# A graph attention layer: masks built in place in a ring of eight, and the residual rows held by head instead of by block

## The chip, the cores and the metric

The kernel runs on one core of one Trainium2 chip. The metric is the device time of one execution in microseconds (us); a run is quoted by the median of its executions. The core's engines work side by side and meet through semaphores: TensorE (PE; its weight loads stand apart as PEld), VectorE (DVE), ScalarE (ACT), GpSimd (POOL) and SyncE (SP). On this kernel SP and POOL mostly issue DMAs. What the profile calls L794 is line 794 of the kernel before.

## The reference

One layer of graph attention with a residual, on 8192 nodes, 256 features and 4 heads of 64. `adj` is an 8192 x 8192 matrix of 0 and 1.

```python
h = jnp.maximum(_layernorm(x, axis=-1), 0.0)
h = (h @ W).reshape(n, HEADS, OUT_DIM)
e_src = jnp.einsum('nhd,hd->nh', h, a_src)
e_dst = jnp.einsum('nhd,hd->nh', h, a_dst)
scores = jax.nn.leaky_relu(e_src[:, None, :] + e_dst[None, :, :], negative_slope=0.2)
scores = jnp.where((adj > 0)[:, :, None], scores, -jnp.inf)
alpha = jax.nn.softmax(scores, axis=1)
out = x + jnp.einsum('ijh,jhd->ihd', alpha, h).reshape(n, 256)
```

The exponential of a leaky ReLU of a sum has two branches, and in each of them it is a product of a factor of row i and a factor of column j. So the attention becomes two masked sums for each head: over the neighbours j for which the sum is positive (the plus mask), and over the others (the minus mask). The factors of j are folded into the rows of h that TensorE sums, the factors of i are applied at the end.

## The kernel before, in words

A setup of some 280 us normalises x, projects it, transposes the first 1024 rows of `adj`, and writes the scaled rows of h with their comparison values to DRAM (`pack`). Then comes the main loop, of which the change is a part. The result rows are cut into 8 blocks of 1024 (`NI`, index `ib`), and each block is done for 4 heads, which gives 32 passes of one block and one head (index `g`; `odd` is its last bit). A pass is 4 batches (`tb`) of 8 tiles (`tt`); a tile is 256 columns j, two to a partition (`b`). The first batch of a pass is written out on its own, the other three are a loop (L200); two passes, an even and an odd one, make up the body of a loop (L195) that TensorE jumps back in after each odd pass.

For one tile the engines do this:

- SP has loaded the packed rows and comparison values of two tiles into one of four slots of `wslot` (L265). A slot is filled again when TensorE is done with its two tiles; that is 6 tiles before the new contents are used.
- ACT compares the row of sums against each column's value and writes bytes into `signs` (L398), one instruction of 128x1024 for each of the two columns of a partition. For tiles 3, 5 and 7 of a batch DVE does the second one (L610), so ACT has 13 of these instructions in a batch and DVE 3.
- DVE ands the signs with `adjT` and the column's bit pattern into the plus mask (L625), and shifts that into the minus mask (L633). Both are in `mask`, which has four buffers.
- TensorE uses the masks as fp8 weights and adds 32 matmuls of 130 columns to the sums in PSUM (L794). It signals `steps` at the end of the tile.

`signs` has two buffers (`NB8`), so ACT's comparison of tile t waits until DVE has masked tile t-2 (`plus_rdy`, L394). `mask` has four (`NC`), so the plus mask of tile t waits until TensorE is done with tile t-4 (`steps`, L622). ACT leaves the PSUM sums of the pass before (L416, six instructions) behind its comparison of tile 2 of the new pass; TensorE may only begin the new pass in a bank that has been emptied (L786, L787). DVE turns these sums into result rows in six steps (`epilogue`, L673 to L695) in the places of batch 1 of the next pass that `first and q == ...` names: between the masks of tiles 4 to 7.

During the first seven blocks DVE also converts the next block's raw `adj` (L480) and moves its transposes from PSUM to `adjT` (L486), twice a batch each, and TensorE transposes it (L730) behind tiles 1 and 5.

The residual: `osb` holds x of one whole block (8 KB in a partition). POOL loads it once for each block and stores the finished block (L312, L316), 1 MB each, in pieces of two whole rows, 2 KB in DRAM; the four epilogues of a block add into it (L695). During the setup the space of `mask` and `osb` serves for other things (`scr`, `osc`).

Of the kernel before, what the change touches and what calls it, by code (L numbers as in the profile page):

```python
# [17 lines left out]
def gat_kernel(nc: bass.Bass, x: bass.AP, adj: bass.AP, W: bass.AP, att: bass.AP, out: bass.AP):  # L18
# [26 lines left out]
    NC = 4  # L45
    NB8 = 2
# [21 lines left out]
    with ctx:  # L68
# [11 lines left out]
        signs = sb("signs", [P, NB8, 2 * F], u8)  # L80
        mask = sb("mask", [P, NC, 2, 2 * F], u8)
# [4 lines left out]
        osb = sb("osb", [P, IT, C], f32)  # L86
# [10 lines left out]
        scr = mask[:, :, :, :].rearrange("p a b c -> p (a b c)").bitcast(f32)  # L97
# [8 lines left out]
        osc = osb[:, :, :].rearrange("p a b -> p (a b)")  # L106
# [65 lines left out]
        fin, pseq, x_ok = sem("fin"), sem("pseq"), sem("x_ok")  # L172
# [113 lines left out]
        def _(pool):  # L286
# [24 lines left out]
            def load_x(ib):  # L311
                pool.dma_start(osb[:, :, :].rearrange("p (t b) c -> p t b c", b=2),  # L312
                               x_t[:, bass.ds(ib * (IT // 2), IT // 2), :, :]).then_inc(x_in, 16)

            def store_out(ib):
                pool.dma_start(out_t[:, bass.ds(ib * (IT // 2), IT // 2), :, :],  # L316
                               osb[:, :, :].rearrange("p (t b) c -> p t b c", b=2)).then_inc(o_st, 16)

            pool.memset(osb[:, :, :], 0.0).then_inc(x_ok, 1)
            pool.wait_ge(fin, 1)  # L320
            load_x(0)
            pool.wait_ge(x_in, 16)
            pool.sem_inc(x_ok, 1)
            with pool.Fori(1, NI) as ib:
                hold(pool, fin, ib * H + 1)
                store_out(ib - 1)
                hold(pool, o_st, ib * 16)
                load_x(ib)
                hold(pool, x_in, ib * 16 + 16)
                pool.sem_inc(x_ok, 1)  # L330
            pool.wait_ge(fin, NI * H + 1)
            store_out(NI - 1)
            pool.wait_ge(o_st, NI * 16)
# [3 lines left out]
        def _(act):  # L337
# [45 lines left out]
            def body(ib, prep):  # L383
# [3 lines left out]
                def at_body(odd, g, tb, first):  # L387
                    n = g * NB + tb
                    for tt in range(BT):
# [4 lines left out]
                        hold(act, plus_rdy, n * BT + (tt + 1))  # L394
                        cm = signs[:, tt % NB8, :].rearrange("p (f b) -> p f b", b=2)
# [30 lines left out]
        def _(dve):  # L426
# [175 lines left out]
            def body(ib, prep):  # L602
                def at_body(odd, g, tb, first):
                    n = g * NB + tb

                    def compare(tt):
# [3 lines left out]
                        dve.tensor_scalar(signs[:, tt % NB8, :].rearrange("p (f b) -> p f b", b=2)[:, :, 1],  # L610
# [3 lines left out]
                    def plus_mask(tt):  # L614
# [16 lines left out]
                    def minus_mask(tt):  # L631
                        dve.wait_ge(plus_rdy, n * BT + (tt + 1 + NB8))
                        dve.tensor_scalar(mask[:, tt % NC, 1, :].bitcast(u32), mask[:, tt % NC, 0, :].bitcast(u32),  # L633
                                          1, TWOS, ALU.logical_shift_right, ALU.bitwise_and).then_inc(masks_rdy, 1)

                    for q in range(BT // 2):
                        plus_mask(2 * q)
                        if first and q == 3:
                            epilogue(g, 2)
                        plus_mask(2 * q + 1)  # L640
                        if first and q == 3:
                            epilogue(g, 3)
                        minus_mask(2 * q)
                        if first and q == 3:
                            epilogue(g, 4)
# [6 lines left out]
                        if first and q == 2:  # L652
                            epilogue(g, 0)
                        if q < 3:
                            compare(2 * q + 3)
                        if first and q == 2:
                            epilogue(g, 1)
                        if first and q == 3:
                            epilogue(g, 5)
# [9 lines left out]
            def epilogue(g, step):  # L669
# [21 lines left out]
                if step == 5:  # L691
                    dve.wait_ge(num_rdy, g + 2)
                    dve.wait_ge(x_ok, (g + (H - 1)) // H + 1)
                    head = osb[:, :, :].rearrange("p r (h d) -> p r h d", h=H)[:, :, (g + (H - 1)) % H, :]
# [7 lines left out]
            for step in range(6):  # L702
                epilogue(NI * H, step)
# [120 lines left out]
```

## Time and profile before

| what | us |
|---|---|
| median of 3 runs (2465.01 to 2469.12) | 2466.59 |
| time of the profiled execution | 2473.66 |
| its span, first to last instruction | 2472.0 |
| PE busy, whole span | 2144.3 |
| DVE busy | 2045.5 |
| ACT busy | 1947.6 |
| POOL busy | 40.9 |

The span is what lies between the first and the last instruction of the profiled execution; the time of that execution is 1.66 us longer. Busy times are sums over the whole span. Three engines are busy for four fifths of it or more, so the sums alone do not say which of them sets the time: a tile needs all three in turn, and how much each may run ahead of the next is set by the buffers. In a view of idle time, `[1.25 <-ACT accs L416]` means that the engine stood idle for 1.25 us before this instruction and that the last thing to come in was the end of ACT's instruction of line 416.

### The profile page before, as it was taken

What the parts mean: (1) busy time and instruction counts of PE and PEld (TensorE: products, weight loads), DVE (VectorE), ACT (ScalarE), POOL (GpSimd) and SP (SyncE); (2) the same over time, 40 slices, a digit from 0 to 9 for tenths busy, and PEclk for the clock granted to TensorE, in tenths of its full rate; (3) what the DMA queues carried; (4) which work ended last, traced back from release to release, by engine and by line L of the source; (5) the groups of instructions that cost most, each with busy time, mean ns of one, the idle gap of its engine ahead of it and who ended that gap; (6) DMA issues with size and microseconds to landing.
All of it is one profiled execution on the core that took longest, in us unless ns stands there. A gap on an engine that the chain in (4) does not pass through costs nothing.

```text
span 2472.0 us, 96253 instructions
## 1 busy us (share of the span) xinstructions
PE 2144.3 (87%) x35416; PEld 2095.9 (85%) x35416; DVE 2045.5 (83%) x3451; ACT 1947.6 (79%) x2131; POOL 40.9 (2%) x62
## 2 busy tenths in 40 slices
PE   2750499999999999999999999999999999999997
PEld 1640499999999999989999899999999999999997
DVE  6678788888888888888888888888888888887676
ACT  1544688887888788888888888888888888889896
POOL 0002100000000000000000000000000000000000
PEclk9985699999999999999999999999999999999999
DMA  6865666667666666667666766666666766653222
GB/s 226 279 197 194 233 192 192 207 190 222 192 192 199 213 207 197 190 196 232 194 190 190 224 197 191 207 188 223 200 191 202 224 191 189 194 177 114 72 84 79
DMA packets 369591, 474.02 MB, mean 192 GB/s; under 512 B 17920, under 2 KB 282624, under 8 KB 369408
## 3 DMA queue, kind: packets, MB, share of 16 engines
q1 hardware_dynamic: 365056, 454.34, 58.4%
q0 software_dynamic: 4352, 16.78, 2.1%
q8 instruction: 171, 2.80, 0.5%
q14 instruction: 12, 0.10, 0.0%
HBM read 445.16 MB, written 25.89 MB: 191 GB/s over the span
## 4 chain that ended last, share of the span: by engine, by line
PE 42%; issue 16%; DVE 15%; ACT 14%; DMA 9%; DVEq 3%; ACTq 1%; SPq 0%; POOL 0%; POOLq 0%
PE acc L794 38%; ACT signs L398 11%; DMA wslot<-pack 8%; DVE mask L633 3%; DVE nat L480 3%; PE tp L730 2%; ACT accs L416 2%; DVE mask L625 2%; DVE accs L677 1%; PE acc L750 1%; DVE accs L673 1%; DVE signs L610 1%; DVE accs L682 1%; PE acc L737 1%; DVEq L625 1%
## 5 line engine op out<-in xcount | busy, mean ns | idle before, releaser
L398 ACT ACTIVATE signs<-srep,wslot 128x1024 int8<-128x1024 f32 x1664 | 1778.3, 1143 | 342.7 <-DVE mask L625 320.7
L794 PE MATMUL acc<-wslot,mask 128*128 128x130 f16 x32768 | 1977.3, 221 | 57.0 <-DVE mask L633 48.1
L794 PEld LDWEIGHTS acc<-wslot,mask 128*128 128x128 fp8e5 x32768 | 1920.8, 98 | 77.1 <-issue 75.4
L625 DVE SCALAR_TENSOR_TENSOR mask<-signs,wslot,adjT 128x512 uint32<-128x512 uint32 x1024 | 751.7, 749 | 342.3 <-ACT signs L398 253.1
L633 DVE TENSOR_SCALAR mask<-mask 128x512 uint32<-128x512 uint32 x1024 | 388.0, 419 | 0.0
L480 DVE TENSOR_SCALAR nat<-raw 128x2048 uint8<-128x2048 int32 x256 | 312.2, 1220 | 1.2 <-DMA raw<-in_adj_dram 1.2
L610 DVE TENSOR_SCALAR signs<-srep,wslot 128x1024 uint8<-128x1024 f32 x384 | 287.6, 749 | 0.0
L787 PE MATMUL acc<-zerob 128*128 128x1 bf16 x192 | 34.6, 180 | 185.7 <-ACT accs L416 149.0
L787 PEld LDWEIGHTS acc<-zerob 128*128 128x128 bf16 x192 | 22.1, 115 | 190.3 <-issue 190.1
L730 PE MATMUL tp<-identb,nat 128*128 128x128 bf16 x2048 | 156.3, 219 | 26.9 <-DVE nat L480 26.9
L486 DVE TENSOR_SCALAR adjT<-tp 128x1024 uint16 (+1 forms) x256 | 175.1, 684 | 0.2 <-PE tp L730 0.2
L730 PEld LDWEIGHTS tp<-identb,nat 128*128 128x128 bf16 x2048 | 124.5, 97 | 40.0 <-issue 37.7
L416 ACT ACTIVATE accs<-acc 128x390 f32<-128x390 f32 x198 | 71.7, 453 | 7.0 <-PE acc L794 7.0
L750 PE MATMUL acc<-osb,mask 128*128 128x264 f32 x256 | 69.6, 395 | 0.2 <-DVE mask L494 0.2
L353 ACT ACTIVATE adjT<-acc 128x256 f32 (+1 forms) x64 | 23.9, 374 | 52.1 <-PE acc L750 52.1
L494 DVE COPY mask<-acc 128x256 f32<-128x256 f32 x64 | 27.2, 425 | 38.8 <-PE acc L737 38.6
L750 PEld LDWEIGHTS acc<-osb,mask 128*128 128x128 f32 x256 | 44.7, 195 | 5.0 <-issue 0.6
L737 PE MATMUL acc<-ident,mask 128*128 128x128 f32 x128 | 25.4, 283 | 27.0 <-ACT mask L347 27.0
L575 DVE TENSOR_TENSOR mask<-adjT,accs 128x1024 f32 x32 | 39.1, 1223 | 9.8 <-ACT raw L380 5.2
L347 ACT ACTIVATE mask<-adjT,osb 128x256 f32 (+1 forms) x64 | 38.3, 601 | 11.0 <-issue 8.3
L673 DVE TENSOR_TENSOR accs<-accs 128x1040 f32<-128x1040 f32 x33 | 40.7, 1235 | 6.6 <-ACT accs L416 6.6
L380 ACT ACTIVATE raw<-mask 128x520 f16<-128x520 f32 x32 | 18.8, 638 | 30.7 <-DVE mask L581 30.7
(85 smaller groups left out, 301.0 us busy)
## 6 DMA issues: line engine op xcount, KB each, us to landing
raw<-in_adj_dram SPq DMA_DIRECT2D x516, 512.0 KB, 4.7
wslot<-pack SPq DMA_DIRECT2D x516, 265.0 KB, 3.1
srep<-srow SPq DMA_DIRECT2D x33, 512.0 KB, 5.0
pack<-wslot SPq DMA_DIRECT2D x16, 530.0 KB, 3.1
pack<-raw SPq DMA_DIRECT2D x16, 530.0 KB, 3.4
adjT<-in_x_dram SPq DMA_DIRECT2D x4, 2048.0 KB, 18.3
osb<-in_x_dram POOLq DMA_DIRECT2D x8, 1024.0 KB, 7.9
out_dram<-osb POOLq DMA_DIRECT2D x8, 1024.0 KB, 6.1
```

Of the source, the lines that this page charges most:

```text
L398: ins = act.activation(cm[:, :, b].bitcast(mybir.dt.int8), srep[:, odd, :], ACT.Identity, bias=kd[:, 2 * k + b:2 * k + b + 1], scale=HUGE)
L416: act.activation(accs[:, 3 * k:3 * k + m, :], acc[:, k, 0:m * GW].rearrange("p (a g) -> p a g", a=m), ACT.Copy).then_inc(out_rdy, 1)
L480: dve.tensor_scalar(nat[:, s, :, :], raw[:, s, :, :], 0.0, float(0x7C), ALU.is_gt, ALU.mult).then_inc(nat_rdy, 1)
L486: dve.tensor_scalar(adjT[:, (m2 // (NT // 2)) % 2, (m2 % (NT // 2)) * 2 + s, :].bitcast(u16), tp[:, s, :].bitcast(u16), 1, None, ALU.logic ...
L610: dve.tensor_scalar(signs[:, tt % NB8, :].rearrange("p (f b) -> p f b", b=2)[:, :, 1], srep[:, odd, :], wslot[:, s, XB:PKB].bitcast(f32)[: ...
L625: dve.scalar_tensor_tensor(out=mask[:, tt % NC, 0, :].bitcast(u32), in0=signs[:, tt % NB8, :].bitcast(u32), scalar=wslot[:, s, XB:PKB].bit ...
L633: dve.tensor_scalar(mask[:, tt % NC, 1, :].bitcast(u32), mask[:, tt % NC, 0, :].bitcast(u32), 1, TWOS, ALU.logical_shift_right, ALU.bitwis ...
L673: dve.tensor_tensor(accs[:, :, 0:G1], accs[:, :, 0:G1], accs[:, :, G1:GW], ALU.add).then_inc(added, 1)
L730: ins = pe.transpose(tp[:, s, i * P:(i + 1) * P], nat[:, s, i, :].bitcast(bf16), identb[:, :])
L750: ins = pe.matmul(acc[:, 2 + b, 0:WE], hnT[:, b, k * P:(k + 1) * P], wext[:, k, :], start=(k == 0), stop=(k == KC - 1))
L787: pe.matmul(acc[:, bank, 0:1], zerob[:, 0:P], zerob[:, 0:1], start=True, stop=False, skip_group_check=True)
L794: ins = pe.matmul(group(i), rows, wts[:, 2 * k + b, m, :], start=False, stop=False, skip_group_check=True)
```

## The change

The two buffers of `signs` and the four of `mask` become eight buffers of plus masks (`plus`, `NC` = 8) and four of minus masks (`minus`, `NM` = 4). ACT and DVE write the comparison's bytes into the plus buffer itself, and DVE masks them in place. So ACT's comparison of tile t no longer waits for DVE's mask of tile t-2, but for TensorE to be done with tile t-8; the same wait stands before DVE's own comparison. The plus mask waits for the comparisons alone, and the minus mask now carries the wait for TensorE's tile t-4.

`osb` now holds two heads of a block, 64 columns each, in two buffers of 2 KB in a partition. POOL loads x and stores the result for each of the 32 passes, in two DMAs of 128 KB each way (one for each `b`), in pieces of 64 values, 256 bytes in DRAM. The first load no longer waits for the first epilogue. The setup's scratch moves with the buffers: `scr` lies in `plus` and `osc` in `minus`, at the same sizes.

```diff
-    NC = 4
-    NB8 = 2
+    NC = 8
+    NM = 4
...
-        signs = sb("signs", [P, NB8, 2 * F], u8)
-        mask = sb("mask", [P, NC, 2, 2 * F], u8)
+        plus = sb("plus", [P, NC, 2 * F], u8)
+        minus = sb("minus", [P, NM, 2 * F], u8)
...
-        osb = sb("osb", [P, IT, C], f32)
+        osb = sb("osb", [P, 2, IT, D], f32)
...
+            def rows_of(t, g, b):
+                return t[:, bass.ds((g // H) * (IT // 2), IT // 2), b, bass.ds((g % H) * D, D)]
+
+            def load_x(g, buf):
+                for b in range(2):
+                    pool.dma_start(osb[:, buf, b::2, :], rows_of(x_t, g, b)).then_inc(x_in, 16)
+
+            def store_out(g, buf):
+                for b in range(2):
+                    pool.dma_start(rows_of(out_t, g, b), osb[:, buf, b::2, :]).then_inc(o_st, 16)
...
+            with pool.Fori(0, NI * H // 2 - 1) as gp:
+                for buf in range(2):
+                    g = gp * 2 + buf
+                    hold(pool, fin, g + 2)
+                    store_out(g, buf)
+                    hold(pool, o_st, g * 32 + 32)
+                    load_x(g + 2, buf)
...
-                        hold(act, plus_rdy, n * BT + (tt + 1))
-                        cm = signs[:, tt % NB8, :].rearrange("p (f b) -> p f b", b=2)
+                        hold(act, steps, n * BT + (tt + 1))
+                        cm = plus[:, tt % NC, :].rearrange("p (f b) -> p f b", b=2)
...
-                        dve.wait_ge(steps, n * BT + (tt + 1))
-                        dve.scalar_tensor_tensor(out=mask[:, tt % NC, 0, :].bitcast(u32),
-                                                 in0=signs[:, tt % NB8, :].bitcast(u32),
+                        masked = plus[:, tt % NC, :].bitcast(u32)
+                        dve.scalar_tensor_tensor(out=masked, in0=masked,
...
-                        dve.wait_ge(plus_rdy, n * BT + (tt + 1 + NB8))
-                        dve.tensor_scalar(mask[:, tt % NC, 1, :].bitcast(u32), mask[:, tt % NC, 0, :].bitcast(u32),
+                        dve.wait_ge(plus_rdy, n * BT + (tt + 1))
+                        dve.wait_ge(steps, n * BT + (tt + 1 + NC - NM))
+                        dve.tensor_scalar(minus[:, tt % NM, :].bitcast(u32), plus[:, tt % NC, :].bitcast(u32),
...
-            pe.sem_inc(plus_rdy, NB8)
```

How the program's instructions stand before and after, in two places. First ACT in the first batch of a pass: its comparisons of tile 2, and the start of the emptying of PSUM (`accs<-acc`). Before:

```order
L179 REGISTER_ALU [waits w_slot1]
L398 ACTIVATE signs<-srep,wslot 128x1024 [waits plus_rdy]
L398 ACTIVATE signs<-srep,wslot 128x1024
L409 REGISTER_ALU
L412 ISA [waits num_rdy]
L416 ACTIVATE accs<-acc 128x390 [waits bank_done]
```

Now:

```order
L179 REGISTER_ALU [waits w_slot1]
L408 ACTIVATE plus<-srep,wslot 128x1024 [waits steps]
L408 ACTIVATE plus<-srep,wslot 128x1024
L419 REGISTER_ALU
L422 ISA [waits num_rdy]
L426 ACTIVATE accs<-acc 128x390 [waits bank_done]
```

No instruction of ACT has moved; the wait of its comparisons has gone from DVE's signal (`plus_rdy`) to TensorE's (`steps`).

Second DVE at the start of a looped batch: the plus masks of tiles 0 and 1, then their minus masks. Before:

```order
L625 ISA [waits steps,cmp_act]
L625 SCALAR_TENSOR_TENSOR mask<-signs,wslot,adjT 128x512
L619 REGISTER_ALU
L625 ISA [waits steps,cmp_act]
L625 SCALAR_TENSOR_TENSOR mask<-signs,wslot,adjT 128x512
L632 REGISTER_ALU
L633 TENSOR_SCALAR mask<-mask 128x512 [waits plus_rdy]
```

Now:

```order
L636 ISA [waits cmp_act]
L636 SCALAR_TENSOR_TENSOR plus<-plus,wslot,adjT 128x512
L630 REGISTER_ALU
L636 ISA [waits cmp_act]
L636 SCALAR_TENSOR_TENSOR plus<-plus,wslot,adjT 128x512
L643 REGISTER_ALU [waits plus_rdy]
L644 TENSOR_SCALAR minus<-plus 128x512 [waits steps]
```

The arithmetic instructions stand in the same order; the wait for TensorE has gone from the plus mask to the minus mask behind it.

## Rows read from the trace of the kernel before

**Rows 1.** Waits, whole span: engine line waited for, us in total, times, longest.
```profile
ACT signs L398 <- DVE mask L625: 320.7, 267, 4.3
DVE mask L625 <- ACT signs L398: 253.1, 266, 9.7
```

**Rows 2.** Two windows: us; busy of PE, PEld, DVE, ACT, POOL; clock, DMA, GB/s.
```profile
305.13:321.23 16.10, 15.75 (x276) 15.61 (x274) 13.75 (x25) 13.87 (x15) 0.00 (x0) 1.00 0.71 220
373.81:389.39 15.58, 15.58 (x275) 15.58 (x273) 13.42 (x24) 13.34 (x13) 0.00 (x0) 1.00 0.67 207
```

**Rows 3.** Timeline of ACT and DVE, 310 to 317: start, us, what, [idle before].
```profile
310.72 1.41 DVE L625 SCALAR_TENSOR_TENSOR mask<-signs,wslot,adjT 128x512 uint32<-128x512 uint32 x2
311.59 7.39 ACT L398 ACTIVATE signs<-srep,wslot 128x1024 int8<-128x1024 f32 x7 [1.08 <-DVE mask L625]
...
316.07 0.75 DVE L625 SCALAR_TENSOR_TENSOR mask<-signs,wslot,adjT 128x512 uint32<-128x512 uint32 x1 [1.31 <-ACT signs L398]
```

**Rows 4.** Timeline of PE: the first and last small stall at a batch's start.
```profile
301.46 3.84 PE L794 MATMUL acc<-wslot,mask 128*128 128x130 f16 x64 [0.28 <-DVE mask L633]
...
2192.62 3.84 PE L794 MATMUL acc<-wslot,mask 128*128 128x130 f16 x64 [0.35 <-DVE mask L633]
```

**Rows 5.** The chain that ended last, 309 to 313: a refill of `wslot`.
```profile
309.71 2.76 DMA wslot<-pack
```

**Rows 6.** Timeline of ACT and PE around the starts of odd passes, and of pass 28.
```profile
343.77 6.35 ACT L398 ACTIVATE signs<-srep,wslot 128x1024 int8<-128x1024 f32 x6 [1.09 <-DVE mask L625]
350.02 2.17 ACT L416 ACTIVATE accs<-acc 128x390 f32<-128x390 f32 x6
350.64 0.16 PE L787 MATMUL acc<-zerob 128*128 128x1 bf16 x1 [1.25 <-ACT accs L416]
...
2209.62 0.16 PE L787 MATMUL acc<-zerob 128*128 128x1 bf16 x1 [1.25 <-ACT accs L416]
2242.70 29.54 PE L794 MATMUL acc<-wslot,mask 128*128 128x130 f16 x512 [1.27 <-DVE mask L633]
2272.07 0.17 PE L787 MATMUL acc<-zerob 128*128 128x1 bf16 x1
```

**Rows 7.** Timeline of DVE, ACT and PE around the starts of two even passes.
```profile
416.34 0.75 DVE L633 TENSOR_SCALAR mask<-mask 128x512 uint32<-128x512 uint32 x2
417.54 2.17 ACT L416 ACTIVATE accs<-acc 128x390 f32<-128x390 f32 x6
420.98 0.16 PE L787 MATMUL acc<-zerob 128*128 128x1 bf16 x1 [3.94 <-issue]
...
2336.43 0.16 PE L787 MATMUL acc<-zerob 128*128 128x1 bf16 x1 [3.80 <-DVE mask L633]
```

**Rows 8.** Timeline of DVE and PE: masks and stalls around tile 6 of odd passes.
```profile
353.43 0.75 DVE L625 SCALAR_TENSOR_TENSOR mask<-signs,wslot,adjT 128x512 uint32<-128x512 uint32 x1 [1.48 <-ACT signs L398]
364.86 9.12 PE L794 MATMUL acc<-wslot,mask 128*128 128x130 f16 x128 [1.93 <-DVE mask L633]
...
2156.33 3.83 PE L794 MATMUL acc<-wslot,mask 128*128 128x130 f16 x64 [1.52 <-DVE mask L633]
```

**Rows 9.** Timeline of PE in the last block: the first and last stall.
```profile
2222.55 3.84 PE L794 MATMUL acc<-wslot,mask 128*128 128x130 f16 x64 [1.24 <-DVE mask L633]
...
2414.80 35.39 PE L794 MATMUL acc<-wslot,mask 128*128 128x130 f16 x614 [0.19 <-DVE mask L633]
```

**Rows 10.** The page's DMA queues: packets, MB, share of 16 engines.
```profile
q1 hardware_dynamic: 365056, 454.34, 58.4%
q0 software_dynamic: 4352, 16.78, 2.1%
```

**Rows 11.** Timeline of ACT and PE after POOL's load of x at 583.
```profile
588.53 4.27 ACT L398 ACTIVATE signs<-srep,wslot 128x1024 int8<-128x1024 f32 x4 [1.86 <-DMA wslot<-pack]
...
594.50 3.83 PE L794 MATMUL acc<-wslot,mask 128*128 128x130 f16 x64 [1.23 <-DVE mask L633]
```

**Rows 12.** DMA issues by line: KB each, median us from issue to landing.
```profile
out_dram<-osb POOLq DMA_DIRECT2D x8, 1024.0 KB, 6.1
```

More of the change, by code:

```diff
@@ L96, in gat_kernel @@
             "p (r c) -> p r c", c=C)
-        scr = mask[:, :, :, :].rearrange("p a b c -> p (a b c)").bitcast(f32)
+        scr = plus[:, :, :].rearrange("p a b -> p (a b)").bitcast(f32)
         hn = scr[:, 0:2 * C].rearrange("p (b c) -> p b c", b=2)
@@ L105, in gat_kernel @@
         x32 = scr[:, 0:2 * 2 * 2 * CT * G1].rearrange("p (s m r g) -> p s m r g", s=2, m=2, g=G1)
-        osc = osb[:, :, :].rearrange("p a b -> p (a b)")
+        osc = minus[:, :, :].rearrange("p a b -> p (a b)").bitcast(f32)
         wext = osc[:, 0:KC * WE].rearrange("p (k c) -> p k c", k=KC)
@@ L308, in _ @@
             pool.wait_ge(coef_rdy, 2)
[L311 to L319, printed above, removed]
@@ L336, in _ @@
+            for g in range(NI * H - 2, NI * H):
+                pool.wait_ge(fin, g + 2)
+                store_out(g, g % 2)
+            pool.wait_ge(o_st, NI * H * 32)
         @block.scalar
@@ L638, in at_body @@
                         if first and q == 3:
-                            epilogue(g, 2)
+                            epilogue(g, odd, 2)
                         plus_mask(2 * q + 1)
                         if first and q == 3:
-                            epilogue(g, 3)
+                            epilogue(g, odd, 3)
                         minus_mask(2 * q)
                         if first and q == 3:
-                            epilogue(g, 4)
+                            epilogue(g, odd, 4)
                         minus_mask(2 * q + 1)
@@ L652, in at_body @@
                         if first and q == 2:
-                            epilogue(g, 0)
+                            epilogue(g, odd, 0)
                         if q < 3:
@@ L656, in at_body @@
                         if first and q == 2:
-                            epilogue(g, 1)
+                            epilogue(g, odd, 1)
                         if first and q == 3:
-                            epilogue(g, 5)
+                            epilogue(g, odd, 5)
                 def at_head(g, odd):
@@ L667, in _, with epilogue @@
             pm = accs[:, :, 0:G1].rearrange("p (r m) g -> p r m g", m=2)
-            def epilogue(g, step):
+            def epilogue(g, odd, step):
                 if step == 0:
@@ L692, in epilogue @@
                     dve.wait_ge(num_rdy, g + 2)
-                    dve.wait_ge(x_ok, (g + (H - 1)) // H + 1)
-                    head = osb[:, :, :].rearrange("p r (h d) -> p r h d", h=H)[:, :, (g + (H - 1)) % H, :]
+                    dve.wait_ge(x_ok[1 - odd], g // 2 + 1)
+                    head = osb[:, 1 - odd, :, :]
                     dve.tensor_tensor(head, head, num[:, :, :], ALU.add).then_inc(fin, 1)
@@ L702, in _ @@
             for step in range(6):
-                epilogue(NI * H, step)
+                epilogue(NI * H, 0, step)
         @block.tensor
@@ L776, in at_body @@
                     for tt in range(BT):
-                        s, k, sl = tt // SLOTT, tt % SLOTT, tt % NC
+                        s, k = tt // SLOTT, tt % SLOTT
+                        masks = plus[:, tt % NC, :], minus[:, tt % NM, :]
                         hold(pe, masks_rdy, n * BT + (tt + 1))
@@ L791, in at_body @@
                                     m = i % 2
-                                    mk = mask[:, sl, m, :].rearrange("p (f b) -> p f b", b=2)
+                                    mk = masks[m].rearrange("p (f b) -> p f b", b=2)
                                     rows = mk[:, (i // 2) * P:(i // 2 + 1) * P, b].bitcast(f8)
```

27 lines of the change are left out of this document (12 added, 15 removed).

## The prediction

> **What bounds the kernel now.** I read the waits first, then a passage of the timeline batch by batch, then the starts of the passes, because the busy sums alone leave PE, DVE and ACT close together. The waits show a pair that waits for each other: ACT's comparisons stood idle for 320.7 us because of DVE's masks, DVE's masks for 253.1 us because of ACT's comparisons [rows 1]. That is what two engines look like when neither may get ahead. Whether it costs anything is decided on PE, and there two batches of the same work can be laid side by side, one in which PE is named as waiting and one in which it is not: 16.10 us and 15.58 us [rows 2]. In the second PE is busy for all of its 15.58 us, at full clock, so 15.58 us is what a batch costs when masks are always there; DVE is busy for 13.42 us of it and ACT for 13.34 us, so both have some 2 us to spare.
>
> What makes the longer batch longer is seen in the hand-over at its end. DVE masks tiles 6 and 7 from 310.72 on; ACT may start tile 0 of the next batch only when the mask of tile 6 is out, at 311.59, after 1.08 us of idling; it does seven comparisons without a break, and DVE, which needs the fourth of them for tile 1, idles for 1.31 us and masks tile 1 at 316.07 [rows 3]. PE then stands for 0.35 us. The same small stall comes 79 times in the seven blocks with preparation, from 0.24 to 0.49 us each, the first at 301.46 and the last at 2192.62 [rows 4].
>
> The rest of PE's idle time lies around the starts of passes. Fifteen passes (the odd ones of the first seven blocks, and pass 28) start after a gap of 1.20 to 1.26 us that ACT's emptying of PSUM ends: ACT is still comparing tile 2 at 343.77 plus 6.35 us, begins to empty at 350.02, and PE starts at 350.64 [rows 6]. Where ACT was early enough there is no gap: at 2272.07 PE goes on without one [rows 6]. The other fourteen (even passes, from 420.98 to 2336.43) start after 3.41 to 4.42 us, 54.5 us in all [rows 7]. Then, in the first batch of odd passes, DVE has the epilogue between its masks, and PE waits at tile 6, for 1.93 us at 364.86 and 1.52 us at 2156.33, or in two parts [rows 8].
>
> **The change part by part**, against the profiled execution's 2473.66 us (span 2472.0, and 1.66 around it); the median shown is 7.07 us below that, and I take this off at the end.
>
> *The hand-over in a batch.* With eight plus buffers ACT's comparison waits for PE's tile t-8, which is long done; what holds it then is the refill of its `wslot` slot, begun when PE ends tile 1 of the batch before. The path from there: the refill takes 2.76 us [rows 5], and with about 0.3 us to issue it and 0.2 us to wake ACT that is 3.3 us; ACT's four comparisons for tiles 0 and 1 take 4.2 us (seven in 7.39, rows 3); 0.2 us to wake DVE, 0.7 us for the mask of tile 1 and 0.4 us for the minus mask: 8.8 us. PE meanwhile does six of eight tiles, 11.7 of its 15.58 us. There are 2.9 us to spare, so the masks are ready and the batch costs 15.58 us. That two passes (the one from 350.64 and the one from 1177.52) ran their later batches at this pace with the old buffers shows that refills, DVE and ACT allow it [rows 2]. Gain: 79 times 0.52 us, 41 us. Bounds: nothing, if ACT is held as long by refills, and 41. I take 37, since the first such stall in each of the 14 odd passes stays, by the working two paragraphs below.
>
> *The wait that moves from the plus mask to the minus mask.* Queued behind a waiting minus mask are DVE's conversion, the next comparison and the next plus mask. It is released by the same PE tile t-4 as the plus mask was, with only the shift left to do for that tile, so DVE is not later by it. The extra wait instructions cost the sequencer tens of ns in a batch where DVE has 2 us: nothing, up to 1 us in a pass if that cover is gone.
>
> *The starts of odd passes and of pass 28.* ACT's program still empties PSUM behind the comparison of tile 2. In the new order it may begin that comparison when the slot of tiles 2 and 3 has come, 3.3 us after PE ended tile 3 of the last batch; PE then has four tiles to go, 7.8 us, and ACT needs 2.1 us. So ACT stands ready about 2 us before PE ends the pass, and empties each bank as PE leaves it, as at 2272.07. Gain: 15 times 1.25, 18.7 us; bounds 0 and 18.7.
>
> *The first batch of an odd pass.* Emptying ends about 0.6 us after PE has ended the pass before; then ACT's comparison of tile 3 (1.15 us) and 0.2 us: DVE masks tile 3 at about 1.95 us after PE's start. Now it does so at 353.43, 2.79 us after the start at 350.64 [rows 6, 8]. From there to the masks of tile 6 DVE has a solid row of work, 11.43 us (353.43 to 364.86), and PE wants them 12.29 us after its start (364.86 less the 1.93 of waiting). So a stall of 1.95 + 11.43 - 12.29 = 1.1 us stays, where 14 passes now have 22.7 us together, and with it the small one at the next batch. Gain 22.7 - 15.4 = 7 us. In two of these passes (364.86 and 1191.74) the longer stall was followed by 128 matmuls in 9.12 us [rows 8]; 614 in 35.39 us make 7.38 us for 128 [rows 9]. A stall of 1.1 us should not be followed by that: the stalls up to 1.8 us were not. Gain 3.5 us. Bounds for the paragraph: 0 and 26.
>
> *The last block*, without preparation: eight stalls from 1.24 us to 0.15 us, 5.2 us together [rows 9]. The same working leaves about 1 us. Gain 4 us.
>
> *The even starts.* The last eviction ended at 419.71 and the masks had been there since 417.1, yet PE starts at 420.98, and the view names no engine [rows 7]. These are the jumps back to the head of the two-pass loop. I leave all 54.5 us. The Trainium skill says, in "Runtime: NRT & Kernel Launch", section "Instruction fetch mechanics", that a taken branch to a target outside the window of instructions that is held must wait for a fetch; this agrees with the row, and by it the gaps stay whatever ACT does, where the view's wording for six of the fourteen ("ACT accs L416") would let them go.
>
> *x and the result by head.* The same 16.78 MB go in rows of 256 bytes: 65536 pieces in 128 transfers of 512 pieces. Prices from both sides [rows 10]: by bytes, as now, 2.1% of the span, 0.41 us of all 16 engines for a transfer; by pieces at the mean of the other queue, 58.4% of 16 spans over 365056 packets, 63 ns each, 2.0 us for a transfer and 8 points more DMA load in all. I take the second, the nearer in size of piece. The epilogue does not wait for it: from the store of a buffer to its next use lie some 130 us. What it can delay is a refill. Now one of the 1 MB loads does that: ACT waits 1.86 us for `wslot` at 588.53, and PE 1.23 us instead of 0.34 at 594.50 [rows 11], while behind the others PE lost 0.15 us at most. With 2.9 us to spare and 2.0 us for a transfer I take 3 us off the gain; the ends are 0, and 0.89 us for every one of 128 transfers, 114 us. The Trainium skill puts in "DMA: Bandwidth & Descriptors", "Specifications", the smallest transfer at line rate at 512 B and says that shorter ones are read, modified and written; no run here shows it yet. If it doubled the stores' 63 ns, the sum here would be the same 3 us or, as an estimate, some 2 us more.
>
> *The ends.* The first load of x now runs beside the loop's first loads, and the last store is two of 128 KB where one of 1 MB took 6.1 us to land [rows 12]: 2 us either way, I take nothing.
>
> Sum: 37 + 18.7 + 7 + 3.5 + 4 - 3 = 67 us. 2473.66 - 67 = 2406.6, less 7.07: 2400 us, 2.7% faster.
>
> **The rivals.**
>
> *The lock moves to the refill.* If a refill takes 3 us longer than the one row I used, the 2.9 us are gone and ACT waits for `wslot` as it now waits for the mask. For it: ACT's 1.86 us at 588.53. Against it: the batches of 15.58 us needed the same refills. Then the batches and tile 6 stay as they are, and the starts and the last block give some 20 us: 2447 us.
>
> *The pieces of 256 bytes cost more than the buffers give (slower).* The place is the refill of `wslot` beside a transfer of x or of the result. At the 0.89 us of 594.50 for each of 128 transfers the kernel loses 114 us and gains 70: 2466.6 + 44 = 2511 us. It decides from 0.55 us for a transfer on. For it: DMA load is already 0.67 to 0.71 in a batch [rows 2]. Against it: transfers of eight times the size now do this once in seven blocks.
>
> *The even starts close too.* If the gap is ACT's after all, as the view says for six of them, another 50 us go: 2350 us. Against it: the 1.3 us between the last eviction and the start at 420.98.
>
> **How the numbers follow.** The forecast has a chance of 0.75; its own range is 2380 to 2428 (gains of 39 to 87 us, from the bounds of the hand-over, of tile 6 and of the DMA term). The refill lock has 0.13, the slower case 0.07, the closing of the even starts 0.05. A range of 2372 to 2446 leaves out the slower case, most of the last case and half of the refill lock. A run of this kernel can tell 0.2%, 5 us, from no change. Faster by more than that: the forecast, the last case and two thirds of the refill lock, 0.88; within it: 0.05; slower: 0.07.
>
> **What would show it.** Right: ACT's waits for DVE's masks near nothing, and waits for `wslot` or for TensorE in their place; batches of 15.6 us throughout; no gap at odd starts; 3.4 to 4.4 us at even starts; about 1 us of stall at tile 6 of odd passes. Wrong: batches still at 16.1 us with ACT behind `wslot` (the first rival), refills that land later beside POOL's transfers and PE stalls that follow them (the second), even starts under 2 us (the third).

## The result, and the profile after

The changed kernel takes 2393.82 us (median of 4 runs, 2389.17 to 2398.85) against 2466.32 us (4 runs): a ratio of 0.9705, 95% interval 0.9679 to 0.9731, 2.9% faster. The forecast was 2400 us, with a range of 2372 to 2446. The profiled span went from 2472.0 to 2397.3 us, 74.7 us less.

The waits of the whole span come first (engine line, waited for: us in total, times, longest):

```profile
ACT plus L408 <- DMA wslot<-pack: 236.1, 125, 7.8
DVE plus L636 <- ACT plus L408: 210.0, 221, 9.0
...
ACT plus L408 <- PE acc L805: 55.7, 33, 5.5
DVE minus L644 <- PE acc L805: 41.3, 26, 2.4
```

ACT's wait for DVE, the 320.7 us of [rows 1], is no longer among them. In its place stand the refill of `wslot` and TensorE, as expected. DVE still waits for ACT; whether that costs anything is again read from PE, in one batch of a prepared block (columns as in [rows 2]):

```profile
450.20:465.79 15.59, 15.59 (x276) 15.59 (x273) 15.55 (x26) 14.54 (x15) 0.00 (x0) 1.00 0.61 195
```

PE is busy for all of it. Of the 79 small stalls at batch starts [rows 4] none is left, apart from the third batches told of below. The start of an odd pass, ACT and PE (start, us, what), then the masks of tiles 2 and 3 on DVE, then PE at tile 6, with the idle time before it in brackets:

```profile
476.49 2.17 ACT L426 ACTIVATE accs<-acc 128x390 f32<-128x390 f32 x6
477.53 0.17 PE L798 MATMUL acc<-zerob 128*128 128x1 bf16 x1
477.68 0.74 DVE L636 SCALAR_TENSOR_TENSOR plus<-plus,wslot,adjT 128x512 uint32<-128x512 uint32 x1
479.83 0.75 DVE L636 SCALAR_TENSOR_TENSOR plus<-plus,wslot,adjT 128x512 uint32<-128x512 uint32 x1 [1.41 <-ACT plus L408]
491.36 0.22 PE L805 MATMUL acc<-wslot,plus 128*128 128x130 f16 x1 [1.60 <-DVE minus L644]
```

ACT began to empty PSUM 1.04 us before PE needed the first bank, and PE's row has no bracket: the 1.25 us of [rows 6] are gone. The stall at tile 6 stays in all 14 odd passes, 1.39 to 1.60 us, 20.1 us together. An even start looks as it did [rows 7]:

```profile
412.82 0.16 PE L798 MATMUL acc<-zerob 128*128 128x1 bf16 x1 [3.37 <-DVE minus L644]
```

The 14 of them cost 53.6 us, against 54.5. Two windows, before and behind this one, and a third behind the even start at 1078.60 show what else such a gap costs (the columns of [rows 2]; the clock is the third number from the end):

```profile
409.40:412.80 3.40, 0.05 (x1) 0.01 (x1) 1.91 (x4) 3.40 (x6) 0.00 (x0) 1.00 0.41 126
412.80:416.20 3.40, 3.38 (x45) 3.40 (x46) 3.18 (x6) 3.40 (x4) 0.00 (x0) 0.67 0.87 270
...
1080.00:1082.00 2.00, 2.00 (x24) 2.00 (x21) 1.11 (x3) 2.00 (x3) 0.00 (x0) 0.50 0.95 280
```

PE stood for 3.4 us and then ran part of the next 3.4 us at the lower level of its clock (a mean of 0.67; at 1080 a whole 2 us at 0.50, which is 1.2 GHz). Counted over the loop, the trace has 75.1 us at half clock before and 54.6 us after. Half of such a stretch is lost where PE works in it: one of 3.4 us turns 7.38 us for 128 matmuls into 9.12 [rows 8, 9]. PE stood idle anyway for 7.4 of the 75.1 us and for 2.9 of the 54.6, so the loss is 33.8 us before and 25.9 after, a gain of 8.0 us.

What is new are PE stalls of 0.30 to 1.40 us at the third batch of twelve passes, eleven of them even, 9.2 us together. One of them, seen on POOL, SP, ACT and PE:

```profile
1226.82 3.29 POOL L321 DMA_DIRECT2D out_dram<-osb  x2 [56.48 <-DVE osb L706]
1232.90 4.27 SPq L265 DMA_DIRECT2D wslot<-pack  x2
1233.87 1.61 POOL L317 DMA_DIRECT2D osb<-in_x_dram  x2 [3.76 <-DMA out_dram<-osb]
1239.67 8.43 ACT L408 ACTIVATE plus<-srep,wslot 128x1024 int8<-128x1024 f32 x8 [3.89 <-DMA wslot<-pack]
1245.63 0.22 PE L805 MATMUL acc<-wslot,plus 128*128 128x130 f16 x1 [1.31 <-DVE minus L644]
```

The refill issued at 1232.90 meets POOL's load of x, issued 1 us later, and lets ACT go at 1239.67. From its issue to its landing it took

```profile
DMA to landing us min/median/max: 6.5/6.5/6.5
```

where the refill of [rows 5] took 2.76. At this place of the 14 even passes of the prepared blocks the refills took 4.6 to 6.6 us, 5.7 in the mean, and each time PE's stall is what the refill took beyond 5.2 us (here 6.5 and 1.31). So the path had about 2.4 us to spare over a refill of 2.76, where the prediction had 2.9; but in the kernel before the refills at this place already took 3.6 to 6.4 us, 4.9 in the mean.

The account by terms, from PE's idle time (stalls of 0.15 us or more) and the lengths of passes (gain in us):

| term | forecast | trace |
|---|---|---|
| hand-over in a batch, 79 x 0.52 | 37 | 41 |
| starts of odd passes and of pass 28 | 18.7 | 18.3 |
| tile 6 of odd passes (22.7 to 20.1) | 7 | 2.6 |
| half clock | 3.5 | 8.0 |
| last block (5.2 to 2.3) | 4 | 2.9 |
| x and result by head; in the trace the third-batch stalls | -3 | -9.2 |
| even starts | 0 | 0.9 |
| loop's first start (282.8 to 279.4) and last pass to end (73.6 to 70.7) | 0 | 6.3 |
| sum | 67 | 70.8 |

3.9 of the 74.7 us are not placed. The 3.4 us at the loop's start can't be credited to the change: kernels below that have the same setup as the new one enter the loop between 279.4 and 283.2 us.

### The profile page after: what moved, and what is told of

It is laid out like the page before. It is cut to its first block, busy times and chain, and to the rows that moved or that the text cites. A ratio compares the mean times of both kernels' runs of the same rounds, so it can differ in the third digit from the quotient of the medians.

```text
span 2397.3 us, 96400 instructions
## 1 busy us (share of the span) xinstructions
PE 2118.4 (88%) x35416; PEld 2086.0 (87%) x35416; DVE 2053.3 (86%) x3451; ACT 1926.1 (80%) x2131; POOL 181.2 (8%) x174
## 3 DMA queue, kind: packets, MB, share of 16 engines
q1 hardware_dynamic: 365056, 454.34, 59.5%
## 4 chain that ended last, share of the span: by engine, by line
PE 68%; issue 10%; DVE 9%; ACT 8%; DMA 3%; DVEq 1%; ACTq 0%; SPq 0%; POOL 0%; POOLq 0%
PE acc L805 62%; ACT plus L408 6%; PE tp L740 4%; DMA wslot<-pack 3%; DVE nat L490 2%; PE acc L760 1%; ACT accs L426 1%; DVE minus L644 1%; DVE accs L688 1%; DVE accs L684 1%; PE acc L747 1%; DVE accs L693 1%; DVE plus L636 0%; ACT wslot L390 0%; DVE plus L621 0%
## 5 line engine op out<-in xcount | busy, mean ns | idle before, releaser
L408 ACT ACTIVATE plus<-srep,wslot 128x1024 int8<-128x1024 f32 x1664 | 1755.1, 1144 | 293.4 <-DMA wslot<-pack 236.1
L805 PE MATMUL acc<-wslot,plus 128*128 128x130 f16 x16384 | 1922.7, 220 | 32.8 <-DVE minus L644 31.7
L805 PE MATMUL acc<-wslot,minus 128*128 128x130 f16 x16384 | 1938.7, 222 | 0.0
L805 PEld LDWEIGHTS acc<-wslot,plus 128*128 128x128 fp8e5 x16384 | 1484.8, 98 | 39.3 <-issue 39.2
L805 PEld LDWEIGHTS acc<-wslot,minus 128*128 128x128 fp8e5 x16384 | 1465.9, 97 | 0.0
L636 DVE SCALAR_TENSOR_TENSOR plus<-plus,wslot,adjT 128x512 uint32<-128x512 uint32 x1024 | 738.5, 747 | 220.3 <-ACT plus L408 210.0
L644 DVE TENSOR_SCALAR minus<-plus 128x512 uint32<-128x512 uint32 x1024 | 390.6, 420 | 41.4 <-PE acc L805 41.3
L621 DVE TENSOR_SCALAR plus<-srep,wslot 128x1024 uint8<-128x1024 f32 x384 | 294.4, 767 | 0.6 <-DMA wslot<-pack 0.6
L321 POOL DMA_DIRECT2D out_dram<-osb x64 | 92.5, 1449 | 1800.0 <-DVE osb L706 953.8
L760 PE MATMUL acc<-minus,plus 128*128 128x264 f32 x256 | 69.2, 394 | 0.2 <-DVE plus L504 0.2
```

Source lines behind the costliest of these rows:

```text
L321: pool.dma_start(rows_of(out_t, g, b), osb[:, buf, b::2, :]).then_inc(o_st, 16)
L408: ins = act.activation(cm[:, :, b].bitcast(mybir.dt.int8), srep[:, odd, :], ACT.Identity, bias=kd[:, 2 * k + b:2 * k + b + 1], scale=HUGE)
L621: dve.tensor_scalar(plus[:, tt % NC, :].rearrange("p (f b) -> p f b", b=2)[:, :, 1], srep[:, odd, :], wslot[:, s, XB:PKB].bitcast(f32)[:, ...
L636: dve.scalar_tensor_tensor(out=masked, in0=masked, scalar=wslot[:, s, XB:PKB].bitcast(u32)[:, j:j + 1], in1=adjT[:, ib % 2, tb * BT + tt, ...
L644: dve.tensor_scalar(minus[:, tt % NM, :].bitcast(u32), plus[:, tt % NC, :].bitcast(u32), 1, TWOS, ALU.logical_shift_right, ALU.bitwise_and ...
L760: ins = pe.matmul(acc[:, 2 + b, 0:WE], hnT[:, b, k * P:(k + 1) * P], wext[:, k, :], start=(k == 0), stop=(k == KC - 1))
```

## The experiments

Each ratio is against the kernel before, timed on the same chip: 2468.6 us beside e1 to e4, 2466.6 beside e5 to e8, 2471.6 beside e9 and e10.

**e1_lock: the old wait put back into the new ring.** The eight buffers stay, but ACT's comparison of tile t waits for DVE's mask of tile t-2 again.

```diff
                         hold(act, steps, n * BT + (tt + 1))
+                        hold(act, plus_rdy, n * BT + (tt + 1))
...
-                        dve.wait_ge(plus_rdy, n * BT + (tt + 1))
+                        dve.wait_ge(plus_rdy, n * BT + (tt + 1 + 2))
...
+            pe.sem_inc(plus_rdy, 2)
```

> The changed kernel (2393.8 us), with one wait more: ACT's comparison of tile t also waits for DVE's mask of tile t-2, as in the kernel before. Ring of eight, masking in place and x by head stay. Theory (the gain is that ACT may run ahead of DVE): 2455 to 2470 us, batches of 16.1 us and gaps of about 1.25 us at odd starts back in the trace. Rival (the gain is from masking in place, or from the wait that moved from the plus to the minus mask): 2390 to 2400 us.

Measured: 2462.2 us, ratio 0.997 (0.9958 to 0.9983). The pair of waits and the long batch come back:

```profile
ACT plus L409 <- DVE plus L637: 296.9, 269, 5.4
DVE plus L637 <- ACT plus L409: 287.0, 329, 9.5
```

```profile
608.62:624.72 16.10, 15.75 (x272) 15.57 (x272) 14.07 (x24) 13.93 (x14) 0.00 (x0) 1.00 0.63 198
```

The gaps at odd starts are back too, 16.5 us together. One wait takes some 65 of the 73 us of gain away (by the ratios), with masking in place and x by head kept. So nearly all of the gain is the distance that ACT may run ahead.

**e4_ring4: the new kernel with a ring of four plus buffers.**

```diff
-    NC = 8
+    NC = 4
...
-        plus = sb("plus", [P, NC, 2 * F], u8)
+        plusb = sb("plus", [P, 8, 2 * F], u8)
+        plus = plusb[:, 0:NC, :]
...
```

> The changed kernel with four plus buffers in use instead of eight, so that ACT may be four tiles ahead of PE at most, and no longer tied to DVE. Theory (it is the depth that counts: from PE's end of tile t-4, ACT's comparisons of two tiles and DVE's masks take 5.8 us or more, and PE does three tiles in 5.5 us): 2450 to 2540 us. Rival (only the tie between ACT and DVE mattered, any ring without it will do): 2390 to 2410 us.

Measured: 2472.84 us, ratio 1.0018 (1.0008 to 1.0027). ACT is now held by TensorE, and the batch shown takes 15.88 us:

```profile
ACT plus L409 <- PE acc L806: 329.7, 397, 4.6
```

```profile
723.87:739.75 15.88, 15.75 (x276) 15.60 (x273) 13.80 (x24) 13.86 (x14) 0.00 (x0) 1.00 0.63 201
```

Dropping the wait for DVE is worth nothing by itself: with four buffers the wait for PE's tile t-4 holds ACT as long (329.7 us, where DVE held it for 320.7). Batches are a little shorter than the 16.10 us before, but PE now also stands for some 1.5 us at the start of the second batch of every even pass, 21.3 us together. Numbers of buffers between four and eight were not run.

**e2_xhead: the kernel before, with x and the result by head only.** Two buffers of `osb` for one head each, two transfers of 128 KB for each load and store, as in the change; signs and masks as before.

```diff
-            def load_x(ib):
-                pool.dma_start(osb[:, :, :].rearrange("p (t b) c -> p t b c", b=2),
...
+            def load_x(g, buf):
+                for b in range(2):
+                    pool.dma_start(osb[:, buf, b::2, :], rows_of(x_t, g, b)).then_inc(x_in, 16)
...
```

> The kernel before (2466.3 us) with only the second part of the change: x and the result by head in pieces of 256 bytes, masks as before. Theory (this part gives nothing and costs a little): 2464 to 2475 us. Rival (the smaller transfers and the shorter end are part of the gain): 2440 to 2462 us. My prediction's slower case (0.89 us for each of 128 transfers): 2500 us or more.

Measured: 2478.16 us, ratio 1.0038 (1.0024 to 1.0052), 9.5 us slower, 3 us beyond the range of the theory. PE's stalls at tiles grow from 54.9 to 63.0 us, the starts go from 73.2 to 71.1 us, and half clock takes 37.1 us instead of 33.8. With the old buffers this part of the change costs about three times what the prediction took off, and far less than the slower rival's 114 us. But it costs it in another way than in the new kernel: 5.5 us of the stalls are at third batches, where most of the small hand-over stalls grew from some 0.34 to 0.52 us, as in

```profile
730.97 3.83 PE L805 MATMUL acc<-wslot,mask 128*128 128x130 f16 x64 [0.53 <-DVE mask L644]
```

and ACT waits for `wslot` nine times in all. That 9.5 us is close to the 9.2 us of third-batch stalls in the new kernel is chance.

**e7_noload: the new kernel without the loads of x.** x is neither loaded nor added to the result; the stores are kept, and so are the waits.

```diff
             def load_x(g, buf):
-                for b in range(2):
-                    pool.dma_start(osb[:, buf, b::2, :], rows_of(x_t, g, b)).then_inc(x_in, 16)
+                pool.sem_inc(x_in, 32)
...
```

> The changed kernel without POOL's loads of x (x is not added, all else the same, stores too). Theory (the load of x delays a refill of wslot, and that makes the stalls of 0.3 to 1.4 us 33 us into even passes, 8 us in all): these stalls go, 2382 to 2390 us. Rival (they come from the epilogue, or from the store): they stay, 2392 to 2398 us.

Measured: 2395.88 us, ratio 0.9725 (0.9692 to 0.9757). The time missed the expectation and lies in the rival's range; but with one of the four runs at 2408.52 its interval reaches from 3 us below the new kernel's ratio to 13 us above, so the time alone says little. The traces say more. The third-batch stalls of even passes fell from eleven (8.3 us) to four (1.3 us), such as

```profile
1110.76 0.22 PE L806 MATMUL acc<-wslot,plus 128*128 128x130 f16 x1 [0.42 <-DVE minus L645]
```

The refills at this place now take 4.7 to 5.6 us, 5.1 in the mean, and again PE stands for what goes beyond 5.2. In pass 14, where the new kernel's refill took 6.5 us:

```profile
DMA to landing us min/median/max: 5.3/5.3/5.3
```

So POOL's load is shown to be what takes most of these refills over 5.2 us, but it is the smaller part of the delay: it adds 0.6 us in the mean to refills that are slow here without it. What else slows them was not tested. The profiled execution of e7 is 4.2 us shorter than that of the new kernel: 7 us less at the third batches of even passes, but 2 us more at tile 6 of odd passes, and the loop starts 1.8 us later. Half clock costs as much as in the new kernel (26.1 us, against 25.9): five of its stretches were 6.8 us long where the new kernel has two of them (the others 3.4 us), but the longer ones lie in part over PE's gaps. Why a stretch is sometimes twice as long was not settled.

**e3_ring_only: the new ring with x and result by block.** The 8 KB for a block's `osb` are found by putting `num` into the free half of `accs` and `oneb` into the setup's space; ACT's emptying waits for the last use of `num` (`fin`).

```diff
-        num = sb("num", [P, IT, D], f32)
...
-        osb = sb("osb", [P, 2, IT, D], f32)
+        osb = sb("osb", [P, IT, C], f32)
...
                 act.wait_ge(num_rdy, g + 1)
+                act.wait_ge(fin, g + 1)
...
```

> The changed kernel with x and the result held and moved by block, 1 MB at a time, as before; to make room, num lies in the free half of the sums and oneb in the scratch, and ACT's emptying waits for the end of the epilogue. Theory (the ring gives all of the gain, and the 8 us of stalls in the third batch of even passes come from transfers of x): 2380 to 2392 us, with those stalls gone from passes without a transfer. Rival (x by head is needed for the gain, or these stalls have another cause): 2394 us or more, stalls as in the changed kernel.

Measured: 2405.14 us, ratio 0.9737 (0.9721 to 0.9753), some 8 us above the new kernel by the ratios, with intervals that just overlap, where 2 to 14 us below were expected. The third-batch stalls do follow the transfers: four long ones (1.87, 0.71, 1.24 and 1.75 us), each behind one of the seven 1 MB loads in the loop, such as

```profile
569.36 0.76 POOL L312 DMA_DIRECT2D osb<-in_x_dram  x1 [5.33 <-DMA out_dram<-osb]
...
582.72 0.22 PE L797 MATMUL acc<-wslot,plus 128*128 128x130 f16 x1 [1.87 <-DVE minus L635]
```

and three of 0.20 to 0.25 us. But half clock costs 1.7 us more, the even starts 2.4 us more, the last pass takes 2.7 us longer to the end, where one store of 1 MB stands instead of two of 128 KB, and the loop starts 1.1 us later. So the third batches cost 6.3 us in even passes here and 8.3 us with x by head: in the new ring the large transfers delay refills almost as much in sum. What by head gives is the end; why the clock and the even starts differ is not settled.

**e6_evict3: PSUM emptied behind the comparison of tile 3 instead of tile 2.** If the odd starts have a microsecond to spare, tile 3's mask can come before the emptying, and tile 6 sooner.

```diff
-                        if first and tt == 2:
+                        if first and tt == 3:
```

> The changed kernel with ACT emptying PSUM behind the comparison of tile 3 instead of tile 2. Theory (the 1.4 us stall at tile 6 of odd passes is DVE's solid row of work that starts with the mask of tile 3, and that waits for ACT's comparison behind the emptying): these stalls go, no gap comes at odd starts, 2370 to 2385 us. Rival (the epilogue is simply too much work for that batch): stalls as before, 2390 to 2400 us; or the emptying comes too late and odd starts get a gap of 1 us, 2395 to 2410 us.

Measured: 2395.87 us, ratio 0.971 (0.9694 to 0.9726): no gain, as the rival with an emptying that comes too late had it. Both halves are seen in one odd pass:

```profile
613.68 0.16 PE L798 MATMUL acc<-zerob 128*128 128x1 bf16 x1 [0.65 <-ACT accs L426]
...
626.63 0.22 PE L805 MATMUL acc<-wslot,plus 128*128 128x130 f16 x1 [0.69 <-DVE minus L644]
```

The tile stalls fall from 31.7 to 20.3 us over the loop, but the starts rise from 54.0 to 60.6 us and even passes are 0.5 us longer. In the new kernel ACT begins to empty 1.04 us before PE's start (477.53 less 476.49), not the 2 us that the prediction had. One more comparison takes about that much, and emptying the first bank takes some 0.6 us in which PE then has to wait.

**e5_pe_loop: TensorE's loop over passes with a body of one pass.** The code of the other engines keeps its two passes, and TensorE's work is the same.

```diff
-                heads(pe, ib, lambda g, odd: None, at_body)
+                with pe.Fori(0, H) as hh:
+                    g = ib * H + hh
+                    at_body(0, g, 0, True)
+                    with pe.Fori(1, NB) as tb:
+                        at_body(0, g, tb, False)
```

> The changed kernel with TensorE's loop made of one pass instead of an even and an odd one, so that it jumps back after every pass, over half as much code. Nothing else moves. Theory (the 3.4 to 4.4 us at even starts are the long jump, and nothing ACT or DVE does): the gap at even starts goes if the shorter loop stays held, 53 us and some 20 us of half clock behind them, less some 15 us of tile 6 stalls that even passes then get too: 2325 to 2350 us; if the shorter jump is as dear, it comes after every pass and the time is 2440 us or more. Rival (the gap is a wait for masks or for ACT's emptying): gaps stay at even starts alone, 2390 to 2400 us.

Measured: 2342.08 us (2340.43 to 2342.64), ratio 0.9492 (0.9476 to 0.9507). Here are the start of an even pass, the stall at its tile 6, and the loop as one window:

```profile
410.12 0.16 PE L798 MATMUL acc<-zerob 128*128 128x1 bf16 x1 [0.28 <-ACT accs L426]
...
423.85 0.22 PE L805 MATMUL acc<-wslot,plus 128*128 128x130 f16 x1 [1.50 <-DVE minus L644]
```

```profile
290.00:2330.00 2040.00, 1990.34 (x34585) 1976.85 (x34583) 1834.64 (x3054) 1801.86 (x1840) 148.51 (x124) 1.00 0.64 199
```

All long gaps are gone and the clock is full throughout, since no gap is left behind which it fell. The packets of the instruction queue fall with them, from 171 in the new kernel to

```profile
q8 instruction: 10, 0.16, 0.0%
```

so the jump back over two passes' code had fetched it each time. The Trainium skill ("Runtime: NRT & Kernel Launch", "Instruction fetch mechanics") says that a taken branch to a target that is no longer held waits for a fetch; the packets agree. The even passes now have the stall at tile 6 too: over the loop tile stalls are 38.7 us, where the new kernel has 31.7. Of the third-batch stalls of even passes one of 0.9 us is left, although x is loaded as before: but for that pass the refills there take 3.7 to 4.9 us.

**e8_both: e5 and e6 together.**

```diff
-                        if first and tt == 2:
+                        if first and tt == 3:
...
-                heads(pe, ib, lambda g, odd: None, at_body)
+                with pe.Fori(0, H) as hh:
...
```

> The changed kernel with both edits: TensorE's loop of one pass, and ACT emptying behind tile 3. If both theories hold, gaps and tile 6 stalls go: 2295 to 2330 us. If only the loop counts: 2325 to 2350 us; if only the emptying: 2370 to 2385 us.

Measured: 2333.67 us, ratio 0.9459 (0.9443 to 0.9475), 8.4 us below e5 alone, but 4 us above the range in which both theories hold. Tile stalls fall to 22.8 us, 16 less, and starts rise from 9.5 to 16.0 us.

**e9_early: e5, with the epilogue's first step moved forward.** Step 0 goes between the plus masks of tiles 2 and 3, where DVE idles for the 1.41 us seen at 479.83, and step 1 takes its old place.

```diff
                         plus_mask(2 * q)
+                        if first and q == 1:
+                            epilogue(g, odd, 0)
...
-                            epilogue(g, odd, 0)
+                            epilogue(g, odd, 1)
                         if q < 3:
                             compare(2 * q + 3)
-                        if first and q == 2:
-                            epilogue(g, odd, 1)
...
```

> The kernel with TensorE's loop of one pass (2342.1 us), and the epilogue's first sum moved from behind the minus masks of tiles 4 and 5 to behind the plus mask of tile 2, where DVE stands idle for 1.4 us until ACT has emptied PSUM and compared tile 3; the second step takes the first one's old place. Theory (the stall of 0.6 to 1.7 us at tile 6 is DVE's solid row of work after the mask of tile 3, and 1.15 us of it now goes into the idle time before): stalls at tile 6 of 0 to 0.5 us, 2305 to 2322 us. Rival (another wait takes its place, or the sum waits for the emptying and delays tile 3): 2335 us or more.

Measured: 2320.00 us (2318.25 to 2322.9), ratio 0.9384 (0.9368 to 0.94), in the range of the theory. It beats both kernels, the new one (0.9705) by some 3%. The moved step is seen where DVE used to wait:

```profile
1306.08 1.24 DVE L684 TENSOR_TENSOR accs<-accs 128x1040 f32<-128x1040 f32 x1 [0.18 <-ACT accs L426]
```

Tile stalls fall from 38.7 to 18.5 us and starts stay at 10.0. The stall at tile 6 is thus DVE's row of work ahead of it, and its place in that row decides.

**e10_before_pe: e5's edit in the kernel before.** If the gaps are the fetch alone, they should go here as well.

```diff
-                heads(pe, ib, lambda g, odd: None, at_body)
+                with pe.Fori(0, H) as hh:
...
```

> The kernel before (2466.6 us) with TensorE's loop of one pass, masks and x as before. Theory (the long jump costs what it costs whatever the masks do; 54 us of gaps and some 30 us of half clock go, and even passes get the 1.25 us gap of odd ones): 2385 to 2415 us, and no long gaps. Rival (the gap at even starts is in part the old order of masks): over 2425 us.

Measured: 2440.55 us, ratio 0.9881 (0.9864 to 0.9897), 25 us above the upper end expected and in the rival's range, though not for the rival's reason. The gaps of 3.4 to 4.4 us are gone, and the instruction queue is again at 10 packets, but an even pass now looks like an odd one:

```profile
415.20 0.16 PE L787 MATMUL acc<-zerob 128*128 128x1 bf16 x1 [1.16 <-ACT accs L416]
...
429.50 0.56 PE L794 MATMUL acc<-wslot,mask 128*128 128x130 f16 x7 [2.03 <-DVE mask L633]
```

Thirty stalls of over 1.2 us at tiles make 59.5 us, and 13 stretches at half clock remain. In those 3.4 to 4.4 us ACT and DVE had been getting ahead; without them the old buffers stall PE in every pass (up to tile 6 of the even passes, 27.0 us instead of 1.8). So the gains are not additive: the change is worth 72.5 us with the two-pass body and 2440.6 - 2342.1 = 98 us (96 by the ratios) with the one-pass body.

## Why the prediction was right, point by point

- *The hand-over*: right in mechanism, and mis-sized by 4 us. e1 takes the gain away with the one wait, and e4 shows that four buffers are too few. The 4 us left for the 14 batches after an odd tile 6 are not there: no small stall follows.
- *The wait moved to the minus mask*: nothing that PE shows. DVE's minus mask stands 41.3 us for TensorE, and the batch of 15.59 us has PE full all the same.
- *The starts of odd passes and of pass 28*: 18.3 of 18.7. The mechanism was right, but ACT began to empty about 1 us before PE's start, not 2, and e6 shows that this leaves no room for one more comparison.
- *Tile 6*: the mis-sized term. Predicted: mask of tile 3 at 1.95 us after the start, 11.43 us of DVE work, masks wanted at 12.29, 1.1 us of stall. Measured in the pass from 477.53: 2.30, then 11.53 (479.83 to 491.36), wanted at 12.23 (491.36 - 1.60 - 477.53), 1.60. The larger part is the emptying: it ends at 478.66, 1.1 us after the start, where 0.6 was taken.
- *Half clock*: 3.5 us predicted from two passes, about 8 us seen. Only stretches after tile 6 were counted; around the starts, six stretches of 6.8 us became two. This made up for tile 6.
- *Last block*: 2.9 instead of 4.
- *x by head*: the step that failed. The sum took 3 us, from 2.0 us for a transfer (63 ns for each piece of 256 bytes) set against 2.9 us to spare; the third batches cost 9.2 us. The prediction had the mechanism and the place right, and the sizes of both terms wrong. The pieces do not appear in the records (last section), and a load adds 0.6 us in the mean to the refill beside it. The slack was worked out with one refill of 2.76 us, but at the third batch of even passes a refill takes 5.1 us without any load of x (e7), and PE stands from 5.2 us on. So about 0.1 us was to spare there, and nearly all that a load adds is lost. Nor is it a price of the pieces: with 1 MB at a time (e3) these batches lose 6.3 us in even passes, with 128 KB 8.3.
- *Even starts*: they stayed, and e5 shows why; the rival in which they close had the wrong cause for them.
- *The ends*: nothing was taken, 6.3 us came. The end is the smaller last store: with 1 MB there (the kernel before, e3, e10) it takes 73.4 to 73.6 us from the last pass's start, in the new kernel 70.7. The 3.4 us at the loop's start lie within the scatter of kernels with the same setup, and are luck.
- *The rivals*: batches did not stay at 16.1 us; but the first rival was right that refills can take 3 us longer than the one row used, which they do at the third batches of even passes. The slower case had the right place, at less than a tenth of its price.

That the total came within some 6 us is in part luck, since errors offset one another: tile 6 and x by head were forecast 10.6 us too favourably, the clock, the hand-over and the ends 14.8 us too unfavourably.

## What to carry to other kernels

Where two engines wait for each other in turn and neither is full, look at a batch in which the third engine does not wait: its length is what deeper buffers can reach, and the path that then comes late (here the refill) says what else must not be put beside it. Its slack is to be read at the place where it will be used: one refill of 2.76 us stood for others of 5 us. A gap at a loop's start that no engine explains may be the jump itself; halving that engine's loop body was worth 52 us here, but it also takes away time in which other engines caught up, so the stall behind it should be priced first. Small transfers cost by what they delay, so place them by the slack of that path.

## What the runs showed of the hardware that was not expected

Pieces of 256 bytes do not stand as packets of their own: POOL's queue has 4096 packets of 4096 bytes for data in either kernel, and the rest are packets of 4 bytes, 16 for each DMA.

```profile
q0 software_dynamic: 6144, 16.79, 2.4%
```

By the Trainium skill ("DMA: Bandwidth & Descriptors", "Specifications") transfers under 512 B fall below line rate; in these records the share rises from 2.1% to 2.4% only.

POOL's issues do last longer in the new kernel: 1.45 us in the mean for a store of 128 KB in 512 pieces, against 0.76 us for one of 1 MB, also in 512 pieces. The size of the pieces is not the reason, since in e2 the same small stores take 0.81 us in the mean, two of them here:

```profile
1266.90 1.62 POOL L322 DMA_DIRECT2D out_dram<-osb  x2 [63.78 <-DVE osb L706]
```

What differs in the rows is the work that DVE does meanwhile. In the new kernel 24 of the 64 stores take 2.39 to 2.49 us, each of them over a whole conversion, and none of the other 40 takes more than 1.36. DVE's one-input operations in turn can run longer beside an issue, here the conversion and the comparison, which otherwise take 1.22 and 0.75 us:

```profile
1228.92 0.88 DVE L621 TENSOR_SCALAR plus<-srep,wslot 128x1024 uint8<-128x1024 f32 x1
1235.09 1.41 DVE L490 TENSOR_SCALAR nat<-raw 128x2048 uint8<-128x2048 int32 x1
```

The first falls into the POOL row at 1226.82 shown above, the second into that at 1233.87. The three-input mask (L636) never took longer than 0.754 us. The Trainium skill ("SBUF — State Buffer", "Who interferes with whom") says that VectorE and GpSimd share one pair of ports, which one of them holds at a time; the lengthened rows on both engines agree with it, and no run here took the issue alone away.
